# One layer of a masked graph transformer on eight cores: Wq loaded in two halves, and a new order of the work up to the first W2 tiles

### What is the reference?

```python
nx = layernorm(x, ln1_g, ln1_b)                       # over the 512 channels
q, k, v = nx @ Wq + bq, nx @ Wk + bk, nx @ Wv + bv    # 512x512 each, 8 heads of 64
scores = where(adj, q @ k.T / sqrt(64), -1e9)         # per graph and head, 64x64
x = x + (softmax(scores) @ v) @ Wo + bo
nx = layernorm(x, ln2_g, ln2_b)
return x + gelu(nx @ W1 + b1) @ W2 + b2               # W1 512x2048, W2 2048x512, all fp32
```

### Which lines change?

Wq was one transfer of 1 MB between the x tiles 0, 1 and the x tiles 2, 3. It is now two transfers of two chunks of 128 inner channels each (512 KB), one behind x tiles 0 and 1, one behind x tiles 2 and 3, with a semaphore each; ScalarE waits for the half that a chunk lies in. ScalarE's and VectorE's calls on the first chunks change places. Beyond that, `PE_ORDER` and the lists of ScalarE, VectorE and GpSimd are put in a new order from the first key blocks to the first W2 tiles. No instruction is added or taken away but the second half of the Wq load.

```diff
--- before.py
+++ after.py
@@ -51,13 +51,13 @@
 
 FIRST_UNITS = [3 * m + which for which in range(2) for m in range(KC)]
 PE_ORDER = [("U", 0, 0), ("U", 0, 3), ("U", 0, 6), ("U", 0, 9), ("U", 0, 1), ("T", 1, 0), ("U", 0, 4),
-    ("U", 0, 7), ("U", 0, 10), ("U", 0, 2), ("S", 0, 0), ("U", 0, 5), ("U", 0, 8), ("S", 0, 1), ("U", 0, 11),
-    ("P", 0, 0), ("U", 1, 0), ("U", 1, 3), ("O", 0, 0), ("U", 1, 1), ("U", 1, 4), ("P", 0, 1), ("W", 0, 0),
-    ("W", 0, 1), ("O", 0, 1), ("U", 1, 6), ("R", 0, 0), ("R", 0, 1), ("U", 1, 7), ("U", 1, 10), ("U", 1, 9),
-    ("W", 0, 2), ("S", 1, 0), ("W", 0, 3), ("U", 1, 2), ("U", 1, 5), ("S", 1, 1), ("R", 0, 2), ("P", 1, 0),
+    ("U", 0, 7), ("U", 0, 10), ("U", 0, 2), ("S", 0, 0), ("U", 0, 5), ("U", 0, 8), ("U", 0, 11), ("S", 0, 1),
+    ("P", 0, 0), ("U", 1, 0), ("U", 1, 3), ("O", 0, 0), ("U", 1, 1), ("P", 0, 1), ("U", 1, 4), ("W", 0, 0),
+    ("W", 0, 1), ("O", 0, 1), ("U", 1, 6), ("U", 1, 7), ("R", 0, 0), ("U", 1, 10), ("R", 0, 1), ("U", 1, 9),
+    ("W", 0, 2), ("S", 1, 0), ("W", 0, 3), ("U", 1, 2), ("U", 1, 5), ("S", 1, 1), ("P", 1, 0), ("R", 0, 2),
     ("U", 1, 8), ("O", 1, 0), ("U", 1, 11), ("R", 0, 3), ("W", 1, 0), ("P", 1, 1), ("W", 1, 1), ("O", 1, 1),
-    ("C", 0, "C11"), ("R", 1, 0), ("W", 1, 2), ("W", 1, 3), ("R", 1, 1), ("C", 0, "C21"), ("M", 1, 1),
-    ("R", 1, 2), ("R", 1, 3), ("D", 0, 0), ("D", 0, 1), ("M", 1, 2), ("D", 0, 2), ("D", 0, 3), ("C", 0, "C12"),
+    ("C", 0, "C11"), ("R", 1, 0), ("W", 1, 2), ("W", 1, 3), ("R", 1, 1), ("C", 0, "C21"), ("R", 1, 2),
+    ("M", 1, 1), ("R", 1, 3), ("D", 0, 0), ("M", 1, 2), ("D", 0, 1), ("D", 0, 2), ("D", 0, 3), ("C", 0, "C12"),
     ("C", 0, "C22"), ("M", 1, 5), ("M", 1, 6), ("D", 0, 4), ("M", 1, 7), ("D", 0, 5), ("M", 1, 4), ("D", 0, 6),
     ("M", 1, 3), ("D", 0, 7)]
...
-        w_loaded = [sem(f"w{c}_loaded") for c in "qkvo"]
+        wq_loaded, w_loaded = [sem(f"wq{c}_loaded") for c in range(2)], [None] + [sem(f"w{c}_loaded") for c in "kvo"]
...
             for half in range(2):
                 for t in range(2 * half, 2 * half + 2):
                     sp.dma_start(x[:, t, :], x_tiles[t]).then_inc(x_loaded[t], 16)
-                if half == 0:
-                    sp.dma_start(w_raw[0][:, :, :], wqkvo[0]).then_inc(w_loaded[0], 16)
+                chunks = slice(2 * half, 2 * half + 2)
+                sp.dma_start(w_raw[0][:, chunks], wqkvo[0][:, chunks]).then_inc(wq_loaded[half], 16)
             sp.dma_start(w_raw[1][:, :, :], wqkvo[1]).then_inc(w_loaded[1], 16)
             for t in range(TILES, NT):
                 sp.dma_start(x[:, t, :], x_tiles[t]).then_inc(x_loaded[t], 16)
...
             rstd_of(0, TILES, NT, TILES)
+            fill_neg(0)
             weight_lo(3, slice(0, KC))
-            fill_neg(0)
             bias_x(0)
+            bias_x(1)
             fill_neg(1)
             fill_neg(2)
-            bias_x(1)
             bias_x(2)
+            w2_lo_of(0)
             bias_x(3)
-            w2_lo_of(0)
             bias_x(4)
             bias_x(5)
             bias_x(6)
+            rstd_of(1, 0, 1, 1)
...
-                act.wait_ge(w_loaded[0], 16)
+                act.wait_ge(wq_loaded[c // 2], 16)
                 act.activation(w_hi[0][:, c, :], w_raw[0][:, c], ACT.Copy).then_inc(w_hi_done[0], 1)
@@ -610,12 +610,12 @@
             first_hi(0, 0)
             wq_hi_of(0)
             first_hi(0, 1)
+            wq_hi_of(1)
             first_hi(0, 2)
-            wq_hi_of(1)
-            wq_hi_of(2)
             first_hi(0, 3)
             first_raw(0, 2)
             first_raw(0, 3)
+            wq_hi_of(2)
             wq_hi_of(3)
...
+            take_k(0, 0)
+            take_k(0, 1)
             affine(1, nxT_hi, nx_hi_done)
             affine(1, nxT_raw, nx_done)
             affine(2, nxT_hi, nx_hi_done)
-            take_k(0, 0)
-            take_k(0, 1)
-            take_k(0, 2)
             affine(2, nxT_raw, nx_done)
-            take_k(0, 3)
             affine(3, nxT_hi, nx_hi_done)
             affine(3, nxT_raw, nx_done)
+            take_k(0, 2)
+            take_k(0, 3)
             exponent(0, 0)
             take_probT(0, 0)
+            w2_hi_of(0)
+            exponent(0, 1)
             take_q(1, 0)
-            exponent(0, 1)
-            w2_hi_of(0)
             take_q(1, 1)
             take_k(1, 0)
             att_hi(0, 0)
+            take_probT(0, 1)
+            w2_hi_of(1)
             take_k(1, 1)
-            take_probT(0, 1)
             att_hi(0, 1)
...
             gelu(0, "C11")
+            ln2_hi(4)
             h_hi_of(0, "C11")
             ln2_affine(5)
-            ln2_hi(4)
             gelu(0, "C21")
             h_hi_of(0, "C21")
             ln2_affine(6)
+            snap(1, 0)
             ln2_affine(7)
             ln2_hi(5)
             ln2_hi(6)
-            snap(1, 0)
+            ln2_hi(7)
             t_hi_of(0)
-            ln2_hi(7)
             t_hi_of(1)
+            gelu(1, "C11")
             t_hi_of(2)
-            gelu(1, "C11")
+            gelu(0, "C12")
             h_hi_of(1, "C11")
...
             nx_raw(0, 0)
+            wq_lo_of(0)
             first_lo(0, 0)
-            wq_lo_of(0)
...
+            take_v(0, 0)
             mask_and_shift(0, 0)
-            take_v(0, 0)
             take_v(0, 1)
+            normalise(0, 0)
+            mask_and_shift(0, 1)
             take_v(0, 2)
-            normalise(0, 0)
             take_v(0, 3)
-            mask_and_shift(0, 1)
             normalise(0, 1)
             att_lo(0, 0)
             residual(0, 0)
             ln2_var(0)
             residual(0, 1)
+            ln2_norm(0)
             ln2_var(1)
-            ln2_norm(0)
             att_lo(0, 1)
             ln2_norm(1)
...
```

More of the change, by code:

```diff
@@ L436, in _ @@
             bias_x(6)
+            rstd_of(1, 0, 1, 1)
             bias_x(7)
-            rstd_of(1, 0, 1, 1)
             rstd_of(1, 1, 2, 2)
             w1_lo_a(0)
+            w2_lo_of(1)
+            w1_sums(1)
             rstd_of(1, 2, 3, 3)
+            fill_neg(3)
             rstd_of(1, 3, 4, 4)
-            fill_neg(3)
-            w1_sums(1)
             rstd_of(1, 4, 5, 5)
-            w2_lo_of(1)
+            w1_lo_a(1)
             w1_lo_s(1)
-            w1_lo_a(1)
+            bias_x1(4)
             rstd_of(1, 5, 6, 6)
-            bias_x1(4)
-            t1_sum(4)
+            t3_sum(4)
             bias_x1(5)
             rstd_of(1, 6, 7, 7)
-            t3_sum(4)
+            t1_sum(4)
             rstd_of(1, 7, 8, 8)
             t3_sum(5)
+            t3_sum(6)
             t1_sum(5)
-            t3_sum(6)
             t1_sum(6)
@@ L463, in _ @@
             operand_lo(3)
+            bias_x1(6)
             w1_sums(2)
-            bias_x1(6)
             w1_lo_a(2)
@@ L652, in _ @@
             att_hi(0, 0)
+            take_probT(0, 1)
+            w2_hi_of(1)
             take_k(1, 1)
-            take_probT(0, 1)
             att_hi(0, 1)
-            take_q(1, 2)
             w1_hi_a(0)
             take_k(1, 2)
+            take_q(1, 2)
             ln2_affine(0)
-            w2_hi_of(1)
             ln2_affine(1)
+            ln2_hi(0)
+            take_q(1, 3)
             take_k(1, 3)
-            take_q(1, 3)
-            ln2_hi(0)
             ln2_hi(1)
             exponent(1, 0)
+            w1_hi_a(1)
             take_probT(1, 0)
             ln2_affine(2)
-            w1_hi_a(1)
             att_hi(1, 0)
@@ L688, in _ @@
             ln2_hi(6)
-            snap(1, 0)
+            ln2_hi(7)
             t_hi_of(0)
-            ln2_hi(7)
             t_hi_of(1)
+            gelu(1, "C11")
             t_hi_of(2)
-            gelu(1, "C11")
+            gelu(0, "C12")
             h_hi_of(1, "C11")
-            act.activation(spare[:, :], minus_half[:, 0:1], ACT.Gelu)
-            gelu(0, "C12")
             h_hi_of(0, "C12")
@@ L700, in _ @@
             h_hi_of(0, "C22")
+            act.activation(spare[:, :], minus_half[:, 0:1], ACT.Gelu)
             t_hi_of(3)
@@ L705, in _ @@
             gelu(1, "C22")
+            h_hi_of(1, "C22")
             gelu(1, "C21")
-            h_hi_of(1, "C22")
             gelu(1, "C12")
@@ L975, in _ @@
             mask_and_shift(1, 0)
+            residual(0, 3)
             ln2_norm(2)
-            residual(0, 3)
             normalise(1, 0)
@@ L995, in _ @@
             ln2_var(5)
+            ln2_norm(5)
             residual(1, 2)
-            ln2_norm(5)
             ln2_var(6)
+            h_lo_of(0, "C11")
             residual(1, 3)
@@ L1001, in _ @@
             ln2_norm(6)
-            h_lo_of(0, "C11")
+            ln2_lo(4)
             ln2_norm(7)
             h_lo_of(0, "C21")
-            ln2_lo(4)
             ln2_lo(5)
+            add(1, "C11")
             ln2_lo(6)
-            add(1, "C11")
             ln2_lo(7)
@@ L1017, in _ @@
             add_acc(0, 0)
+            add_acc(0, 1)
             add(1, "C22")
-            add_acc(0, 1)
             add_acc(0, 2)
```

### What did one profiled run look like?

One profiled execution on the slowest core, in us unless ns is written; L12 is line 12 of the kernel. 1 busy time (PEld: TensorE's weight loads), 2 busy tenths in 40 slices (PEclk: granted clock), 3 DMA queues, 4 the chain that ended last, 5 costly groups with the idle time before them and its releaser, 6 DMA issues.

```text
span 292.7 us, 5215 instructions; the slowest of 8 cores (291.2 to 292.7 us)
## 1 busy us (share of the span) xinstructions
PE 279.0 (95%) x1772; PEld 232.1 (79%) x1772; DVE 158.3 (54%) x227; ACT 144.2 (49%) x223; POOL 129.0 (44%) x103
## 2 busy tenths in 40 slices
PE   0699999999999999999999999999999999999995
PEld 0599888888888878878888888888888888888884
DVE  3678579843508999686936344243243342432453
ACT  2565771454380387667855364364454354542400
POOL 2214361089300244964396823935755556353000
PEclk9999999999999999999999999999999999999999
DMA  6988000400003000000203004003003021020024
GB/s 166 310 263 268 12 2 2 141 5 0 2 0 111 1 2 2 1 2 1 72 2 141 2 2 143 1 0 146 0 10 134 2 83 61 2 73 0 0 110 180
DMA packets 6074, 17.99 MB, mean 61 GB/s; under 512 B 800, under 2 KB 1184, under 8 KB 5536
## 3 DMA queue, kind: packets, MB, share of 16 engines
q1 hardware_dynamic: 5904, 17.63, 18.1%
q10 hardware_dynamic: 144, 0.02, 0.0%
HBM read 15.55 MB, written 2.10 MB: 60 GB/s over the span
## 4 chain that ended last, share of the span: by engine, by line
PE 93%; DMA 3%; ACT 2%; issue 1%; DVE 0%; SPq 0%; ACTq 0%; DVEq 0%
PE lin L89 9%; PE lin L91 8%; PE lin L90 8%; PE ps_out L89 5%; PE ps_r L89 5%; PE ps_r L90 5%; PE ps_r L91 5%; PE ps_out L90 5%; PE ps_out L91 5%; PE ps_x L89 5%; PE ps_x L91 5%; PE ps_x L90 4%; DMA wq_lo_raw<-in_wqkvo 3%; PE ps_z L91 3%; PE ps_z L90 3%; PE ps_z L89 3%
## 5 line engine op out<-in xcount | busy, mean ns | idle before, releaser
L876 DVE TENSOR_TENSOR x<-ps_r,x 128x512 f32<-128x512 f32 x30 | 20.8, 692 | 55.1 <-PE ps_r L91 55.1
L584 ACT ACTIVATE snaps<-ps_x 128x512 f32<-128x512 f32 x21 | 12.6, 600 | 37.9 <-PE ps_x L91 37.9
L866 DVE TENSOR_TENSOR h_lo<-h_lo_raw,h_hi 128x512 fp32r<-128x512 f32 x32 | 24.2, 763 | 11.0 <-ACT h_hi L606 11.0
L406 POOL TENSOR_TENSOR w_lo<-w_lo_raw,w_hi 128x1024 fp32r<-128x1024 f32 x7 | 17.0, 2425 | 28.7 <-ACT w_hi L555 28.7
L599 ACT ACTIVATE h_lo_raw<-h_lo_raw,cols 128x512 f32<-128x512 f32 x21 | 15.2, 724 | 21.6 <-DVE h_lo_raw L861 21.6
L89 PE MATMUL ps_out<-w_hi,h_lo 128*128 128x512 f32 x64 | 25.0, 390 | 0.3 <-DVE h_lo L866 0.3
L91 PE MATMUL ps_out<-w_hi,h_hi 128*128 128x512 f32 x64 | 24.9, 389 | 0.0
L90 PE MATMUL ps_out<-w_lo,h_hi 128*128 128x512 f32 x64 | 24.9, 389 | 0.0
L333 POOL TENSOR_TENSOR rstd<-var_eps,minus_half 128x1 f32<-128x1 f32 (+2 forms) x12 | 8.4, 700 | 36.3 <-DVE var_eps L835 30.5
L89 PE MATMUL ps_r<-w_hi,h_lo 128*128 128x512 f32 x60 | 23.5, 391 | 0.0
L91 PE MATMUL ps_r<-w_hi,h_hi 128*128 128x512 f32 x60 | 23.4, 389 | 0.0
(11 more groups left out here) (185 smaller groups left out, 759.6 us busy)
## 6 DMA issues: line engine op xcount, KB each, us to landing
w_lo_raw<-in_w SPq DMA_DIRECT2D x16, 512.0 KB, 4.6
x<-in_x SPq DMA_DIRECT2D x8, 256.0 KB, 10.3
out<-x SPq DMA_DIRECT2D x7, 256.0 KB, 2.1
wq_lo_raw<-in_wqkvo SPq DMA_DIRECT2D x1, 1024.0 KB, 8.9
wk_lo_raw<-in_wqkvo SPq DMA_DIRECT2D x1, 1024.0 KB, 12.0
wv_lo_raw<-in_wqkvo SPq DMA_DIRECT2D x1, 1024.0 KB, 14.7
wo_lo_raw<-in_wqkvo SPq DMA_DIRECT2D x1, 1024.0 KB, 20.2
bv_all<-in_rows SPq DMA_DIRECT2D x1, 256.0 KB, 16.2
```

The costliest lines, as they stand in the source:

```text
L406: pool.tensor_tensor(w1_lo[n % 2][:, 4:8], w1_raw[n % 2][:, 4:8], w1_hi[n % 2][:, 4:8].bitcast(F32), ALU.subtract).then_inc(w1s_split, 1)
L584: act.activation(snaps[:, j], ps_x[:, :], ACT.Copy).then_inc(snap_done[j], 1)
L866: dve.tensor_tensor(lo, raw, hi.bitcast(F32), ALU.subtract).then_inc(h_split[c], 1)
L876: dve.tensor_tensor(x[:, tile], acc_bank(n, tile), x[:, tile], ALU.add).then_inc(acc_added, 1)
```

### How long did it take before?

| quantity | value |
|---|---|
| time, median of 3 | 293.81 us |
| profiled execution, its own time | 294.32 us |
| its span, slowest core | 292.7 us |
| spans of the eight cores | 291.2 to 292.7 us |
| TensorE busy | 279.0 us (95%) |
| VectorE busy | 158.3 us (54%) |
| ScalarE busy | 144.2 us (49%) |
| GpSimd busy | 129.0 us (44%) |
| share of the span that lies on TensorE in the chain that ended last | 93% |
| granted TensorE clock | 1.000 on all cores |

### What was expected?

TensorE was taken to bound the kernel, gapless from 27 to 60 us, so only its idle time could be won: 293.8 - 1.6 (earlier start), new orders counted as zero, = 292.2 us, range 291.3 to 293.3 us.

### What happened to the run time?

New time over old: 0.9984, so close to no change.

The changed kernel takes 293.34 us (median of 15 runs, 292.95 to 294.49); the kernel before, run beside it, takes 293.81 us. The ratio is 0.9984, with a 95% interval of 0.9977 to 0.9992: faster by about 0.5 us, where 1.6 us were forecast. Ratios and means over several executions leave out the rare ones in which the cores of one die ran some per cent longer at a lower granted clock. The profiled execution took 293.54 us (294.32 us before), its slowest core 292.2 us (292.7 us), and the cores lie between 290.5 and 292.2 us (291.2 to 292.7 us).

A forecast was written before the change was run, and what follows sets the result against it.

The forecast's parts named there:

- The half should have landed before 9.35 us: Loading at the start: the first half of Wq lands before ScalarE finishes nx_hi at 9.35 us, so wq_hi follows straight.
- TensorE starts 1.6 us earlier: First query matmul: wq_hi done at 9.98 us, TensorE starts at about 10.1 us instead of 11.69 us.
- VectorE's norms of tiles 2 and 3: Start of the kernel: these norms, begun at 15.48 us behind the Wq split, come forward by 1.1 to 1.6 us.
- What is won at the start arrives at the end: After the first query matmul: TensorE is gapless, so the 1.6 us won at the start shortens the whole time.
- The new orders: zero: Later work: new orders win at most 0.4 + 0.3 us (bT copy, first h_lo), may bring short waits; counted as zero.
- The feared way to the slower side: A reordered ScalarE copy or late norm of tiles 2 and 3 stops TensorE 2 us or more: 294.3 us; slower 0.06.

### Why was the prediction wrong?

**The main cause.** The gain was to come from the load, and the load gave almost nothing, because half of Wq does not arrive much earlier than the whole. Counted from its issue, the whole took 8.4 us to land (mean of the eight cores, over three kernels that load it whole) and the first half 8.1 us (over three kernels that split it). The split made pieces of 4 KB that lie 8 KB apart out of a transfer without gaps, and the rate fell with it: between 6 and 9 us the cores received 278 GB/s (mean) before and 172 GB/s after. With the split put alone into the kernel before, the time was 293.69 us against 293.86 us, ratio 0.9994 (0.9986 to 1.0003). With all new orders and Wq whole it was 293.45 us, ratio 0.9987 (0.9978 to 0.9996): the orders make 0.4 of the 0.5 us that the change measured.

**"The half should have landed before 9.35 us": failed.** This step had no working behind it: it took for granted that half of the bytes land at least 1.5 us sooner than the whole, whose first chunk ScalarE could take at 10.91 us. In the changed kernel the half landed at 9.5 to 11.2 us, depending on the core. One explanation, that the transfers behind it in the queue share its engines, gives only a part: with nothing issued behind it, the half took 7.1 us instead of 8.1 us, at 143 GB/s on core 0 with its engines 85 to 89% busy, and with only Wk and later loads held back it took 8.1 us, the same. What did matter is how it is read. The half was 128 pieces of 4 KB that lie 8 KB apart. With each half laid out in memory as one run of 512 KB, and nothing else changed, core 0 received 279 and 356 GB/s between 6 and 8 us instead of 168 and 119, the half landed 1.6 us sooner, and the kernel took 293.04 us (ratio to the kernel before 0.9971, 0.9957 to 0.9985). Why spaced pieces are slow just there stays open. In the changed kernel the second half, read with the same spacing some 5 us later, came at 162 ns a packet (mean), and the first at 441 ns; but where everything behind the first half was held back until it had landed, the second half took 338 ns a packet too.

The Trainium skill, "DMA: Bandwidth & Descriptors", section "Latency and other measured facts", gives 0.2 us for an access to the off-chip memory on average and 2 us at high load. The packets of the first half in the changed kernel spread about as widely: of the same 4 KB size the shortest took 0.16 us and the longest 2.0 us. That memory latency is what makes them slow is not shown.

The same page, section "Queues, rings and completion order", says that each DMA engine takes up descriptors in the order of its ring. The run that held Wk back agrees: the half took 8.1 us with and without Wk behind it. The 1.0 us that the half won when x tiles 2 and 3 and the second half were held back as well does not follow from this order, and its mechanism is open.

**"TensorE starts 1.6 us earlier": right only where the half is there in time.** With the halves laid out apart, the copy of Wq followed the copy of nx directly, and the first query matmul came 2.83 us after the first transpose on all cores. For the core that the forecast was made from, whose first transpose was at 7.19 us, that is 10.0 us, against 10.1 us forecast. In the changed kernel the mean core started at 11.02 us instead of 11.45 us, 0.4 us of the 1.6 us. Even this is in part the scatter of single executions: over three kernels with Wq whole and three with the spaced halves the mean start is 11.2 and 11.0 us. VectorE's norms of tiles 2 and 3, forecast to come forward by 1.1 to 1.6 us, came forward by 0.2 us on the mean core, and by 0.7 us with the halves laid out apart.

**"What is won at the start arrives at the end": held.** With the halves laid out apart the mean core began chunk 2 of the queries 0.9 us earlier than before in the profiled executions, and over all executions its span is 1.0 us shorter (291.64 to 290.63 us), the new orders included.

**One core was taken for all.** The forecast used the profile of the slowest core, whose wait for the copy of Wq was 2.4 us; over the eight cores the waits ran from 0.7 to 2.9 us, 1.8 us on average, and 0.7 us of each is the copy itself and stays. So the mean core could win 1.1 us there and not 1.6 us. After the change another core was slowest, with a wait of 2.8 us. With the halves laid out apart every core was down to 0.7 us, and the time was still only 0.8 us under the kernel before, orders included: this step would have failed with a prompt load too.

**"The new orders: zero": failed.** They took 0.6 us out of the middle, 270.9 to 270.3 us between the same two matmuls, in the changed kernel as with the orders alone. The 0.4 us wait of TensorE behind the bT copy is gone. All of TensorE's idle gaps from chunk 2 on add up to 0.7 us before and 0.4 us after, so about 0.3 us of the gain is idle time; the rest lies in no gap that the profile shows, and its source is open. The prediction had allowed this at most 0.7 us and written none of it into the sum. The wait did not hang on one exchange: with the transposes of the probabilities moved ahead of those of tile 2 and nothing else, it vanished, a 0.24 us wait behind attT_lo came in its place, and the time stayed at 293.98 us (ratio 1.0005, 0.9994 to 1.0015).

**What the prediction did not see: the end.** From the last matmul to the end of the span a core takes 3.7 to 3.8 us in all three kernels with one Wq load, 3.9 to 4.0 us in the three with two loads, and 4.2 us in the two with two loads and one wait more on SyncE. So each instruction added to SyncE's list went with about 0.2 us at the end of the span. Not all of it reaches the time: the time is longer than the slowest core's span by 1.6 us with one load, by 1.4 us with two, and by 1.6 us again with the wait (means over the executions). No run isolated the mechanism.

**The sum, as measured on the mean core:** in the two profiled executions 0.5 us won in the head, 0.6 us in the middle, 0.2 us lost at the end, where the forecast had 1.6, 0 and 0. The head's 0.5 us is mostly scatter: over the three kernels with a whole Wq, chunk 2 starts at 17.35, 17.13 and 16.78 us, and over the three with spaced halves at 16.82, 16.84 and 17.17 us. Over all executions the changed kernel's mean core is 0.45 us shorter (291.6 to 291.15 us), which leaves the head about 0.1 us (an estimate: 0.45 - 0.6 + 0.2 gives 0.05 us, and the mean starts of chunk 2 over those kernels, 17.1 and 16.9 us, differ by 0.15 us).

The feared way to the slower side, a new stop of 2 us or more, did not occur; the longest new wait found in the changed kernel is 0.2 us, at the transposes of the first probabilities of group 1, behind VectorE's normalising of them. No core of the kernel before waits there. With the orders alone one core waited 0.4 us at the same place, and with the halves laid out apart one core waited 1.27 us and was the slowest (291.8 us), so the fear was not idle.

### What carries over to other kernels?

Before you count on a transfer cut in half, look at how its rows lie in memory and at what rate the engines deliver in that stretch: here the engines were 91% busy at 182 GB/s with the spaced half, and 87% busy at 268 GB/s with the whole, so that half of the bytes came hardly sooner. Read such a wait on all cores, since the slowest core sets the time and changes from one execution to the next. Cut the span at matmuls that have the same number in both kernels; here that gave the middle to 0.1 us, which the total could not. For the head, where cores and executions scatter by more than the gain, one profile of each kernel is too little: two of them gave 0.5 us, and the spans of 50 and 15 executions leave about 0.1 us.

### What was not expected of the hardware?

TensorE's pace in the first 18 us varies from core to core, and by more than the split was worth. Core 5 of the kernel before does four 256-column matmuls in 0.85 us from 12.68 us on, which is one column a cycle at 1.2 GHz, and in 0.48 us from 18.71 us on, nearer the pace of 2.4 GHz, while the column of the granted clock reads 1.00 throughout. The change of pace came at 15.0 to 17.8 us on the cores of that profile, and at 13.8 to 16.9 us after the change. Two cores with the same start (11.69 and 11.72 us) changed pace at 17.8 and 15.0 us, and reached chunk 2 at 18.15 and 17.05 us. In both the engine had made its first transposes near 7 us and then waited for Wq for about 2.5 us.
